# First rope attention: values with tokens on partitions, scaled and added to the running total in one VectorE operation per query tile

### Which function is being tuned?

```python
def _L2_attn_ref(x, w_aq, w_ak, w_av, w_ao):
    q = jnp.einsum('btm,mhd->bthd', x, w_aq)
    k = jnp.einsum('btm,mhd->bthd', x, w_ak)
    v = jnp.einsum('btm,mhd->bthd', x, w_av)
    q = _rope(q)
    k = _rope(k)
    s = jnp.einsum('bihd,bjhd->bhij', q, k) / D_HEAD
    ...
    s = s - jnp.asarray(INF_APPROX, x.dtype) * mask
    p = jax.nn.softmax(s, axis=-1)
    o = jnp.einsum('bhij,bjhd->bihd', p, v)
    r = jnp.einsum('bihd,hdm->bim', o, w_ao)
    return r
...
    x = _layernorm(x + _L2_attn_ref(x, L2_attn_w_aq, L2_attn_w_ak, L2_attn_w_av, L2_attn_w_ao), axis=-1)
```

### Which lines change?

`attn2` calls a new function in place of `rope_attention`. Wv·Wo of each head is split into two f32r parts, and x times it (`xw`, tokens on partitions) is computed in blocks of four heads and one token tile, one block in each unit up to the 29th, four in the first. The value matmuls take the transposed probabilities as the stationary operand and `xw` as the moving one, 128 columns at a time, so that queries are on the partitions. The reciprocal sum is then one number per partition: one operation per query tile scales and adds to `total`, which starts as the transposed x. After 8 heads, four transposes turn `total` back. Projections run three units ahead instead of two, and keys and queries are projected together in the last step of a unit.

```diff
+def token_attention(core, name, front, head, *, x):
...
+    AHEAD = 3
...
+        misc = [core.psum[:, RING + k, :] for k in range(2)]
+        val = core.psum[:, 7, :]
...
+                    if V > AHEAD:
+                        pe.wait_ge(xw_ready, min(V + 1, blocks))
...
+                def head_block(m):
+
+                    b, h, t = m // 8, m % 8 // 4, m % 4
+                    to, at = block_bank(m), slice(b * T + t * P, b * T + (t + 1) * P)
...
+                    if to is not val:
+                        pe.wait_ge(raw_ready[0], max(m, AHEAD))
+                    nc.tensor.matmul(to, x_hi[:, at], wvo_hi[:, 4 * h:4 * h + 4, :].rearrange("p g d -> p (g d)"), start=True, stop=False)
+                    nc.tensor.matmul(to, x_hi[:, at], wvo_lo[:, 4 * h:4 * h + 4, :].rearrange("p g d -> p (g d)"), start=False, stop=False)
+                    nc.tensor.matmul(to, x_lo[:, at], wvo_hi[:, 4 * h:4 * h + 4, :].rearrange("p g d -> p (g d)"), start=False, stop=True).then_inc(xw_psum, 1)
...
+                def values(U, queries):
+                    g = U % G
+                    if queries[0] == QT - 1:
+                        pe.wait_ge(xw_ready, blocks_before(U))
+                        if U >= 1:
+                            pe.wait_ge(added, U)
...
+                    for q in queries:
+                        for k in range(q + 1):
+                            last = nc.tensor.matmul(val[:, q * P:(q + 1) * P], p_t[:, U % 2, k, q * P:(q + 1) * P], xw[:, k, g, :],
+                                                    start=k == 0, stop=k == q)
...
+                def between(U, n):
+                    V = U + AHEAD
+                    if n == 0 and U == 0:
+                        head_block(0)
+                    if n == 1:
+                        if U == 0:
+                            head_block(1)
+                            head_block(2)
+                        elif block_of(U) < blocks:
+                            head_block(block_of(U))
+                        if U >= 1:
+                            values(U - 1, (3,))
+                    if n == 2:
+                        if U == 0:
+                            head_block(3)
+                        else:
+                            values(U - 1, (2, 1, 0))
+                        if U > 1 and U % G == 1:
+                            turn_back(U // G - 1)
+                    if n == 3 and V < NU:
+                        project_q(V)
+                        project_k(V)
...
+                for K in range(steps):
+                    U, n = K // QT, K % QT
+                    if K + 1 < steps:
+                        exponential(K + 1)
+                    copy_t(K)
+                    if n == 0 and U + AHEAD - 1 < NU:
+                        unrotated(U + AHEAD - 1, 0)
+                        unrotated(U + AHEAD - 1, 1)
...
+                    if n == 2 and U >= 1 and block_of(U) < blocks:
+                        copy_block(block_of(U))
...
+                def normalise(U):
+                    dve.wait_ge(values_done, U + 1)
...
+                    for q in range(QT):
+                        last = nc.vector.scalar_tensor_tensor(total[:, b, q, :], val[:, q * P:(q + 1) * P], rinv[:, U % 2, q:q + 1], total[:, b, q, :],
+                                                              ALU.mult, ALU.add)
+                    last.then_inc(added, 1)
...
+                for K in range(steps):
+                    U, n = K // QT, K % QT
+                    if K + 1 < steps:
+                        maximum(K + 1)
+                    copy_t(K)
+                    if n == 0 and U >= 1:
+                        inverse_sums(U - 1)
...
+                    if n == 2 and U >= 1:
+                        normalise(U - 1)
...
-        rope_attention(core, "a2", front, head, x=core.x, heads=1)
+        token_attention(core, "a2", front, head, x=core.x)
```

More of the change, by code:

```diff
@@ L2162, in _, with copies, block_of, blocks_before @@
                 add_out(B - 1)
+def token_attention(core, name, front, head, *, x):
+    nc = core.nc
+    G = 8
+    NU = B * G
+    RING = 5
+    AHEAD = 3
+    w, w_loaded, tables, tables_loaded = front.w, front.w_loaded, front.tables, front.tables_loaded
+    half = P // 2
+    halves = [(0, half), (half, 0)]
+    order = (3, 0, 2, 1)
+    steps = NU * QT
+    v_at, o_at = 2 * P, 3 * P
+    blocks = 2 * NT
+    copy_on_dve = (3, 0)
+    def copies(K, on_dve):
+        return sum((order[k % QT] in copy_on_dve) == on_dve for k in range(K + 1))
+    def block_of(U):
+        return U + QT - 1
+    def blocks_before(U):
+        b, g = U // G, U % G
+        return 8 * b + (4 if g < 4 else 8)
+    with Stage(core, name) as st:
+        raw, swapped, rot = (st.sb(n, [P, 2, T]) for n in ("raw", "swapped", "rot"))
+        qs, ks = (st.sb(n, [P, 3, T]) for n in "qk")
+        total = st.sb("total", [P, B, QT, P])
+        xw = st.sb("xw", [P, QT, G, P])
+        wvo_hi, wvo_lo = (st.sb(f"wvo_{n}", [P, G, P], F32R) for n in ("hi", "lo"))
+        w_hi, w_lo = (st.sb(f"w_{n}", [P, G, 2, P], F32R) for n in ("hi", "lo"))
+        x_hi, x_lo = (st.sb(f"x_{n}", [P, N], F32R) for n in ("hi", "lo"))
+        mask = st.sb("mask", [P, T])
+        probs = st.sb("probs", [P, 4, T])
+        p_t = st.sb("p_t", [P, 2, QT, T])
+        nmax = st.sb("nmax", [P, 8])
+        rsum, rinv = (st.sb(n, [P, 2, QT]) for n in ("rsum", "rinv"))
+        swap_loaded = [st.sem(f"{n}_swapped") for n in "qk"]
+        raw_ready = [st.sem(f"{n}_raw_ready") for n in "qk"]
+        cos_ready = [st.sem(f"{n}_cos_ready") for n in "qk"]
+        (w_rounded, w_split, x_rounded, x_split, wvo_rounded, wvo_split, mask_zeroed, mask_set, proj_ready, prep_psum, sin_ready, qk_ready,
+         s_ready, max_ready, probs_ready, pt_psum, copied_dve, copied_act, rinv_ready, xw_psum, xw_ready, values_done, added,
+         turned, sum_done) = (st.sem(n) for n in (
+             "w_rounded", "w_split", "x_rounded", "x_split", "wvo_rounded", "wvo_split", "mask_zeroed", "mask_set", "proj_ready", "prep_psum",
+             "sin_ready", "qk_ready", "s_ready", "max_ready", "probs_ready", "pt_psum", "copied_dve", "copied_act", "rinv_ready",
+             "xw_psum", "xw_ready", "values_done", "added", "turned", "sum_done"))
+        total_set = [st.sem(f"{n}_total_set") for n in ("even", "odd")]
+        ring = [core.psum[:, k, :] for k in range(RING)]
+        misc = [core.psum[:, RING + k, :] for k in range(2)]
+        val = core.psum[:, 7, :]
+        with nc.Block() as block:
+            @block.sync
+            def _(sp):
+                head.sync(sp)
+                for V in range(NU):
+                    for j in range(2):
+                        sp.wait_ge(raw_ready[j], V + 1)
+                        if V >= 1:
+                            sp.wait_ge(qk_ready, 2 * V - 1 + j)
+                        for lo, hi in halves:
+                            sp.dma_start(swapped[hi:hi + half, j, :], raw[lo:lo + half, j, :]).then_inc(swap_loaded[j], 16)
+            @block.gpsimd
+            def _(pool):
+                def rotate(V):
+                    for j, to in enumerate((qs, ks)):
+                        pool.wait_ge(swap_loaded[j], (V + 1) * 32)
+                        nc.gpsimd.tensor_tensor(swapped[:, j, :], swapped[:, j, :], tables[:, 2 * j + 1, :], ALU.mult).then_inc(sin_ready, 1)
+                        pool.wait_ge(sin_ready, 2 * V + j + 1)
+                        pool.wait_ge(cos_ready[j], V + 1)
+                        if V >= 3:
+                            pool.wait_ge(s_ready, QT * (V - 2))
+                        nc.gpsimd.tensor_tensor(to[:, V % 3, :], rot[:, j, :], swapped[:, j, :], ALU.add).then_inc(qk_ready, 1)
+                head.gpsimd(pool)
+                pool.wait_ge(tables_loaded, 16)
+                for V in range(NU):
+                    rotate(V)
+            @block.tensor
+            def _(pe):
+                def project_q(V):
+                    b, g = V // G, V % G
+                    if V < G:
+                        pe.wait_ge(w_split, g + 1)
+                    if g == 0:
+                        pe.wait_ge(x_split, b + 1)
+                    if V > AHEAD:
+                        pe.wait_ge(xw_ready, min(V + 1, blocks))
+                    elif V == AHEAD:
+                        pe.wait_ge(xw_ready, QT)
+                    if V >= 1:
+                        pe.wait_ge(raw_ready[0], V)
+                    nc.tensor.matmul(misc[0], w_hi[:, g, 0, :], x_hi[:, cols(b)], start=True, stop=False)
+                    nc.tensor.matmul(misc[0], w_lo[:, g, 0, :], x_hi[:, cols(b)], start=False, stop=False)
+                    nc.tensor.matmul(misc[0], w_hi[:, g, 0, :], x_lo[:, cols(b)], start=False, stop=True).then_inc(proj_ready, 1)
+                def project_k(V):
+                    b, g = V // G, V % G
+                    if V >= 1:
+                        pe.wait_ge(raw_ready[1], V)
+                    if V - AHEAD > G:
```

(245 more changed lines are left out.)

### Where does the old version spend its time?

One profiled execution on the slowest core, in us unless ns is written; L12 is line 12 of the kernel. 1 busy time (PEld: TensorE's weight loads), 2 busy tenths in 40 slices (PEclk: granted clock), 3 DMA queues, 4 the chain that ended last, 5 costly groups with the idle time before them and its releaser, 6 DMA issues. The chain is left out here.

```text
span 1788.2 us, 27849 instructions
## 1 busy us (share of the span) xinstructions
PE 1633.5 (91%) x8911; PEld 1063.8 (59%) x8929; DVE 1037.2 (58%) x2511; ACT 1017.0 (57%) x2184; POOL 767.5 (43%) x715
## 2 busy tenths in 40 slices
PE   5899998896997999999889999999989999978998
PEld 3567653353895666666455555555448887434786
DVE  5856675630224655555456666666558887662675
ACT  4534555542423555555556666666538887754786
POOL 1235533117252566666266555655324442122363
PEclk8999998998999999999999999999989999989999
DMA  1008231001114222222121111111036652000330
GB/s 42 2 18 194 55 123 82 1 1 42 65 44 127 59 59 60 59 59 59 60 55 41 48 47 39 47 48 41 20 109 236 224 216 98 4 0 22 140 114 24
DMA packets 61865, 124.67 MB, mean 70 GB/s; under 512 B 14258, under 2 KB 29477, under 8 KB 55228
## 3 DMA queue, kind: packets, MB, share of 16 engines
q1 hardware_dynamic: 59580, 119.24, 22.7%
q0 software_dynamic: 2144, 3.70, 0.7%
HBM read 79.05 MB, written 11.02 MB: 50 GB/s over the span
## 5 line engine op out<-in xcount | busy, mean ns | idle before, releaser
L1992 ACT ACTIVATE h_probs<-psum,h_nmax 128x512 f32<-128x512 f32 (+3 forms) x256 | 133.2, 526 | 119.0 <-DVE h_nmax L2073 64.0
L2073 DVE CUSTOM_DVE_ANT_0 psum<-psum,h_mask 128x512 f32<-128x512 f32 (+3 forms) x256 | 122.7, 510 | 83.3 <-PE psum L1876 80.3
L917 ACT ACTIVATE psum<-psum,f_b 128x512 f32<-128x512 f32 x200 | 132.3, 662 | 30.0 <-PE psum L874 30.0
L1804 POOL TENSOR_TENSOR h_swapped<-h_swapped,rope_tables 128x512 f32<-128x512 f32 x64 | 81.8, 1279 | 152.8 <-DMA h_swapped<-h_raw 152.6
L840 POOL TENSOR_TENSOR e_lo<-e_gated,e_hi 128x512 fp32r<-128x512 f32 x59 | 76.0, 1288 | 147.8 <-ACT e_hi L929 147.8
L1992 ACT ACTIVATE a_probs<-psum,a_nmax 128x512 f32<-128x512 f32 (+3 forms) x128 | 67.5, 528 | 121.4 <-DVE a_nmax L2073 73.6
L1804 POOL TENSOR_TENSOR a_swapped<-a_swapped,a2f_a_tables 128x512 f32<-128x512 f32 x64 | 83.2, 1300 | 122.8 <-DMA a_swapped<-a_raw 122.7
L952 DVE TENSOR_TENSOR e_lo<-psum,e_hi 128x512 fp32r<-128x512 f32 x168 | 114.8, 683 | 25.3 <-ACT psum L917 25.3
L126 PE MATMUL psum<-rope_tables,mean_w 128*128 128x256 f32 x490 | 121.5, 398 | 7.3 <-ACT h_raw L1982 2.8
L1883 PEld LDWEIGHTS psum<-ident,h_probs 128*128 128x128 f32 x640 | 71.4, 141 | 80.4 <-issue 52.8
L1883 PE MATMUL psum<-ident,h_probs 128*128 128x128 f32 x640 | 115.1, 287 | 1.7 <-ACT h_probs L1992 1.4
(11 more groups left out here) (496 smaller groups left out, 4124.5 us busy)
## 6 DMA issues: line engine op xcount, KB each, us to landing
e_gate<-gates SPq DMA_DIRECT2D x39, 1024.0 KB, 4.6
a_swapped<-a_raw SPq DMA_DIRECT2D x128, 128.0 KB, 2.3
h_swapped<-h_raw SPq DMA_DIRECT2D x256, 64.0 KB, 2.0
e_gate<-gates SPq DMA_DIRECT2D x16, 512.0 KB, 7.2
f_w<-in_l_experts SPq DMA_DIRECT2D x32, 128.0 KB, 4.6
slots<-a_empty SPq DMA_DIRECT2D x1, 2600.0 KB
f_w<-in_l_experts SPq DMA_DIRECT2D x9, 256.0 KB, 4.9
e_got<-slots SPq DMA_DIRECT2D x7, 325.0 KB, 5.4
```

The costliest lines, as they stand in the source:

```text
L917: nc.scalar.activation(to, hidden_bank(n), ex.act_func, **bias(n)).then_inc(act_ready, 1)
L1804: nc.gpsimd.tensor_tensor(swapped[:, j, :], swapped[:, j, :], tables[:, 2 * j + 1, :], ALU.mult).then_inc(sin_ready, 1)
L1992: nc.scalar.activation(probs[:, j % 4, 0:(q + 1) * P], ring[j % RING][:, 0:(q + 1) * P], ACT.Exp, scale=-1.0, bias=nmax[:, j % 8:j % 8 + 1 ...
L2073: nc.vector.tensor_tensor_reduce(s, s, mask[:, (QT - 1 - q) * P:], scale=-1.0, scalar=-SENT, op0=ALU.add, op1=ALU.min, accum_out=nmax[:, j ...
```

### What were the times without the change?

| | before |
|---|---|
| time, median of 3 | 1799.9 us (1792.04 to 1802.42) |
| the profiled execution: its own time, its span | 1790.62 us, 1788.2 us |
| busy over the span: PE / DVE / ACT / POOL | 91% / 58% / 57% / 43% |
| first to last reciprocal of the stage, 31 units | 591.2 to 866.2 us: 275.0 us, 8.87 us a unit |
| PE busy, 740 to 770 us | 29.38 of 30.00 us, clock granted 1.00 |
| DVE, ACT, POOL busy, 740 to 770 us | 16.27, 16.19, 18.75 us |

### What happened to the run time?

Run time went down by 1.5%.

The kernel after takes 1772.35 us (median of 4 runs, 1768.27 to 1776.33), the kernel before 1801.16 us beside it; the ratio is 0.985, with an interval of [0.9809, 0.9892]. The medians are 28.8 us apart, the ratio says 1.5%.

The account below looks back on a forecast made before the run. TensorE was taken to bound the stage, then the chain to the next unit's first transposes. Its stream shortens by at most 28 us, but chain and wait leave 0.12 us a unit, 4 us in all: 1796 us, range 1780 to 1811.

Parts of the forecast that it names:

- a chain through VectorE longer by 0.46 us in each unit: From value matmuls to the next unit's first transposes: four 128-column operations (1.15 us) replace one 0.69 us normalisation, adding 0.46 us.
- a new wait for ScalarE's copy: The block shares a bank with the query projection, so it waits for ScalarE's copy, now behind two exponentials; no separate size.
- TensorE bounds the stage: In the changed stage TensorE is busy about 98% of a unit of 8.87 us, so its stream counts first.
- the change takes 0.7 to 0.9 us a unit off TensorE's stream: Per unit, 0.60 us of transposes and 1.12 us of output projection go, 0.69 us of block comes; at most 28 us.
- the values as ten products: Value matmuls come as ten 128-column products instead of four long ones; added weight loads were allowed 0.1 to 0.3 us.
- most of the saving will not show: The longer chain and new wait hide most of TensorE's saving, leaving 0.12 us less a unit, 4 us in 32 units.
- the loop: The cycle through the VectorE chain and the block's wait for ScalarE's copy, estimated at 8.6 to 8.9 us a unit.
- the start of the stage is even: A third projection, four blocks, a split of Wv·Wo and fewer filler matmuls at the stage's start were taken as even.

### Why was the prediction wrong?

The prediction expected a gain of some 4 us. The kernel gained 28.8 us by the medians, and the changed stage is 27.7 us shorter in the traces. The step that failed is the one that gave most of TensorE's saving back: a chain through VectorE longer by 0.46 us in each unit, and a new wait for ScalarE's copy. The chain grew by 0.18 us, and the wait is 0.11 us.

The main cause: each steady unit fell from 8.96 to 8.07 us, because the six projection matmuls (1.38 us) moved into the stretch in which TensorE waits for normalisation, maximum and exponential anyway. The output projection had filled that stretch, and its removal made the room. Of these 27.7 us, 25.8 us lie between the first and the last reciprocal of the stage and 2.7 us ahead of them; behind them the stage is 0.8 us longer.

A unit is the sum of two stretches. The first runs from the scores of the unit's first query tile to the transposes of its probabilities, and is as long as the chain through VectorE and ScalarE or TensorE's work in it, whichever is longer. The second is all TensorE work and waits behind these transposes.

| kernel | first stretch | second stretch | unit, us | kernel, us |
|---|---|---|---|---|
| before | 2.73 | 6.23 | 8.96 | 1801 |
| before, output projection cut to 8 of 512 columns | 2.73 | 6.24 | 8.96 | 1805 |
| before, projections moved into the first stretch | 3.55 | 5.54 | 9.08 | 1801 |
| before, both | 2.91 | 5.53 | 8.45 | 1780 |
| after | 2.91 | 5.16 | 8.07 | 1772 |
| after, key projection moved back out of the first stretch | 2.91 | 5.63 | 8.54 | 1782 |
| after, scaled additions moved behind the next unit's first maximum | 2.73 | 5.33 | 8.07 | 1777 |
| after, four 128-column transposes and a 512-column matmul put back | 3.55 | 5.82 | 9.37 | 1813 |

- That TensorE bounds the stage, so that its stream counts first: wrong as a reason. It was read from a busy share of 29.38 of 30.00 us. With the output projection of the kernel before cut to 8 of its 512 columns, some 0.7 us of TensorE's work left each unit and the unit stayed at 8.96 us, with a wait of 0.85 us at the transposes where there had been 0.22 us. The Trainium skill's page "Perfetto Trace Analysis", section "Identifying the Most-Contended Engine", warns that the matmul busy share is not a good measure of how close TensorE is to its roofline. No run here measured the roofline; what these runs show is that a share of 98% left 0.7 us in a unit whose removal gained nothing.
- That the change takes 0.7 to 0.9 us a unit off TensorE's stream, at most 28 us in all: that the gain came out as large is luck. The sum took 0.60 and 1.12 us for the removed matmuls from records that overlap; by their starts they are 0.43 and 0.85 us, and with the 0.69 us of the new block only 0.59 us of work is gone; the rest of the 0.89 us is, by difference, 0.30 us less of waiting and gaps. Nor is the gain a sum of work removed. A matmul that leaves the first stretch is worth nothing by itself, as long as TensorE waits there. One that stands in the second is worth most of its time: the key projection of 0.69 us, put back there, made the unit 0.47 us longer. The terms that carry the gain are -1.38 us for the projections and -0.43 us for the spreading transposes, +0.69 us for the block and 0.05 us more in the other steps behind the transposes, and +0.18 us in the first stretch: together -0.89 us. The prediction saw that the projections take the output projection's place as cover, but gave the move no term in its sum.
- That the values as ten products cost 0.1 to 0.3 us more for weight loads: they cost nothing that shows. Up to the start of the next matmul they take 0.89 and 1.34 us, 2.23 us in all; the four long ones took 0.96 and 1.30 us.
- That most of the saving will not show, as the chain grows by 0.46 us: this is the step that failed. The chain grew by 0.18 us. The four operations do take 1.13 us instead of 0.69 us, but they start 0.20 us after the first scores, where the normalisation of before started at 0.42 us, when ScalarE's copy of the spread sums had ended (742.28 + 0.60 = 742.88, normalisation at 742.97). And the chain's length was not the limit by itself: with the four operations moved behind the next unit's first maximum it was 2.73 us again, and the unit stayed at 8.07 us, since the block then waited as much longer.
- That a second wait, of the block for ScalarE's copy, is new, and the loop comes to 8.6 to 8.9 us: the wait exists, but the block starts 0.22 us after the transpose ahead of it, of which 0.11 us is that transpose. The prediction gave this wait no size of its own. The loop closes at 8.07 us.
- That the start of the stage is even: it was better. From the norm's first matmul to the first reciprocal it is 40.8 us instead of 43.5 us, and the first four steps took 38.9 us and take 32.6 us. No run took this apart. The granted clock differed in the former stretch (0.69 and 0.80 from 570 to 590 us before, 1.00 and 0.66 after); from 590 us on, through these four steps, it was 1.00 in both.

What stays open is the split of the last 0.38 us, between the kernel before with both edits (8.45 us) and the kernel after (8.07 us). Between them lie the spreading transposes (0.43 us less), the block (0.69 us more) and the wait of the values for a shared bank (0.65 us in the former, none in the latter). The traces show each, but no run has one alone.

### What carries over to other kernels?

Before summing an engine's removed work, cut its stretch at the points where it waits for another engine: work ahead of such a wait is free up to the length of the other engines' chain, and removing it gives nothing unless other work can move into its place. That move needs a free PSUM bank as much as free time: the same projections moved in the old layout gained nothing, as the stretch, still holding the output projection, became 0.82 us longer, and the values then waited 0.65 us for a bank that they shared. A busy share near 100% in modelled matmul records is no proof that an engine's work sets the pace; taking one matmul out and looking at the length of a unit is.

### What did the runs show of the hardware?

Weight loads of 128x128 f32 have a duration of 0.19 us in the records, yet 20 of them for the ten value products of a unit hid behind matmuls that step by 0.11 us (12 in 1.34 us).

Four independent scaled additions of 128 columns took 1.13 us together, 0.28 us each, although their single records average 0.34 us; one 512-column multiply took 0.69 us.

In the traced execution of the kernel before with its output projection cut, the clock granted fell early in the stage. This is its busy time in stretches of 10 us; the columns are stretch, length, busy time of PE, PEld, DVE, ACT and POOL, clock granted, DMA share and GB/s:

```profile
600.00:610.00 10.00, 8.31 (x31) 5.32 (x30) 4.31 (x14) 4.19 (x12) 6.11 (x5) 0.83 0.21 47
610.00:620.00 10.00, 6.37 (x31) 4.23 (x30) 7.12 (x13) 4.17 (x13) 5.91 (x4) 0.96 0.09 20
620.00:630.00 10.00, 7.34 (x27) 4.27 (x25) 6.53 (x9) 3.33 (x9) 6.62 (x5) 0.84 0.24 54
630.00:640.00 10.00, 8.74 (x32) 6.17 (x33) 5.18 (x13) 4.39 (x12) 1.53 (x3) 0.69 0.24 52
```

In the kernel before the same stretches were granted 1.00. The four stretches above mix the lower level of 1.2 GHz with the full one of 2.4 GHz: the projections from 605.25 us step by 0.42 us, those of the steady unit by 0.23 us. TensorE had waited 0.81 us at the transposes just before, but the steady unit waits 0.85 us there and keeps the full clock. That the missing work brought the fall about is not shown. It is one execution, the longest of ten; in the kernel with the projections moved as well, the same stretches were granted 1.00. Nor is the clock all of the lost time: two VectorE operations that split x and the weights took 1.50 and 1.75 us at 611 to 614 us, where the unit ahead has 0.42 and 0.68 us.
